# Layer norm, 2x2 matrix scan and a folded feed-forward on eight cores: weights laid out anew, bias split moved, queue and engine orders rewritten

### What is the reference?

```python
# per sequence x (2048 x 1024), layer norms without weights
xn = rms_norm(layernorm(x))
M = (xn @ W_m.T).reshape(T, 256, 2, 2); M = M / max(norm(M), 1e-6)
S[t] = M[t] @ M[t-1] @ ... @ M[0]            # prefix products over the 2048 tokens
h = (S @ v_vec).reshape(T, 512)
x = x + layernorm(x) + out_scale * (h @ W_proj.T)
z = layernorm(x)
x = x + tanh(z @ weight @ aux_weight1 @ aux_weight2 + bias)
```

### What was edited?

- `w123`, the product of all weights, lies over `w1` and no longer over W_m's tile; the third piece's second load of x goes over W_m's tile, W_proj's raw load over the first slot of x, the scale over `xn`.
- `w3` is loaded in four quarters, each as soon as the `fold1` that reads its place has ended, where before two halves waited for the last `fold1`.
- The split of the bias row into three bf16 rows moves from GpSimd to VectorE, in five steps between the statistics of the first pieces.
- The scale (0.5 MB) is loaded right behind the first piece of x; tile 3 of the second piece goes ahead of W_m.
- SyncE's queue mixes the turning transfers and the stores tile by tile.
- On VectorE each two-step operation of the tree is cut into its products and its sum, with other work put between some of them.
- The orders of all engines are new; `fold2` now lies among the last `scan_in`.

```diff
-SLOT2 = (1, 0, 2)
+SLOT2 = (1, 0)
+        w123 = nc.alloc_sbuf_tensor_at("w123", [128, 8, D], BF16, offset=xs_base + 2 * 16384).ap()
-        wpx = xs[:, 2]
-        scaleb = xs[:, 0, 0, :]
+        wpx = xs[:, 0]
-        w123 = nc.alloc_sbuf_tensor_at("w123", [128, 8, D], BF16, offset=ws_base).ap()
+        xthird = nc.alloc_sbuf_tensor_at("xthird", [128, 4, D], F32, offset=ws_base).ap()
+        scaleb = nc.alloc_sbuf_tensor_at("scaleb", [128, D], F32, offset=xn_base).ap()
...
# sync_program
+            e.dma_start(out=scaleb, in_=sb_d).then_inc(scale_in, 16)
+            load_wp()
+            for i in (0, 1, 2):
+                load_second(i)
-            turn(1)
-            store(0)
-            turn(2)
+            turn(1, 1)
+            store(0, 0)
+            turn(1, 2)
+            store(0, 1)
...
# pool_program
+            def load_w3(i):
+                wait_full(e, "f1", 2 * i + 1)
+                e.dma_start(out=w3[:, 2 * i:2 * i + 2, :],
+                            in_=w3_d[:, 2 * i:2 * i + 2, :]).then_inc(w3_in[i], 16)
-            for i in range(4):
-                e.dma_start(out=ws[:, i], in_=ws_d[i]).then_inc(ws_in[i], 16)
-            for jt in range(4):
-                e.dma_start(out=xs[:, SLOT1[1], jt, :],
-                            in_=x_v[1, :, jt // 2, jt % 2, :]).then_inc(x_in[1][jt], 16)
+            load_first(1, 3)
+            for i in (0, 1, 3, 2):
+                load_ws(i)
+            for jt in (1, 0, 2):
+                load_first(1, jt)
             load_w1(0)
             load_w1(1)
-            load_w2(0)
             load_first(2)
-            load_w2(1)
             load_w2(2)
             load_first(3)
-            load_w2(3)
-            split_bias()
+            for i in (3, 0, 1):
+                load_w2(i)
...
# tensor_program
+            turn(3, 2)
             fold1(7)
-            scan_in(2, 0, 0)
...
+            turn(3, 3)
+            scan_in(3, 0, 0)
+            fold2(0)
+            scan_in(3, 0, 1)
+            fold2(1)
+            scan_in(3, 1, 0)
+            fold2(2)
+            scan_in(3, 1, 1)
+            proj(0, 0)
+            fold2(3)
...
# vector_program
+            def split_bias(i):
+                bias, rest = brow[:, 0, :], brow[:, 1, :]
+                if i == 0:
+                    e.wait_ge(bias_in, 48)
+                    done["bias", i] = step(e.tensor_copy(bias3[:, :], bias))
+                    return
+                e.wait_ge(v_step, done["bias", i - 1])
+                if i == 1:
+                    done["bias", i] = step(e.tensor_tensor(rest[64:, :], bias[64:, :], bias3[64:, :],
+                                                           OP.subtract))
...
             stats_in(0, 0, 1)
+            split_bias(0)
...
-            up_half(0, 0)
-            norm_mul(0, 1)
-            up_half(0, 1)
+            norm_mul(0, 0)
+            norm_mul(0, 1)
+            up_half_mul(0, 0)
+            up_half_mul(0, 1)
+            up_half_add(0, 0)
+            up_half_add(0, 1)
```

More of the change, by code:

```diff
@@ L156, in build_nc @@
         w2_in = [sem(f"w2_in{i}") for i in range(4)]
-        w3_in = [sem(f"w3_in{i}") for i in range(2)]
+        w3_in = [sem(f"w3_in{i}") for i in range(4)]
         wpx_in, scale_in = sem("wpx_in"), sem("scale_in")
@@ L229, in sync_program @@
-            wait_full(e, "f1", 7)
-            e.dma_start(out=scaleb, in_=sb_d).then_inc(scale_in, 16)
[L231 to L237, removed]
-            turn(1)
-            store(0)
-            turn(2)
[L241 to L244, removed]
+                if q == 0:
+                    e.wait_ge(xn_ready, 12)
+                elif q == 1:
+                    e.wait_ge(wp_folded, 1)
+                else:
+                    wait_full(e, "m", 3, 1, 1)
@@ new lines, in load_second, with load_wp, turn @@
+                e.dma_start(out=(xs[:, SLOT2[q]] if q < 2 else xthird).rearrange(
+                    "p (par jj) d -> p par jj d", par=2), in_=x_v[q]).then_inc(x2_in[q], 16)
+            def load_wp():
+                e.wait_ge(xn_ready, 8)
+                e.dma_start(out=wpx, in_=wp_d).then_inc(wpx_in, 16)
+            def turn(q, jt):
+                n = 4 * q + jt
+                if q < 2:
+                    wait_full(e, "m", q + 2, 1, 1)
+                else:
+                    wait_full(e, "f", q - 2, jt)
+                e.wait_ge(xn2_ready, n + 1)
+                e.dma_start_transpose(
+                    out=xnT[:, q % 2, :, 128 * jt:128 * (jt + 1)],
+                    in_=xn[:, ring(n), :]).then_inc(tr[ring(n)], 16)
@@ new lines, in store @@
+            def store(q, jt):
+                e.wait_ge(y_ready, 4 * q + jt + 1)
+                e.dma_start(out=y_v[q, :, jt // 2, jt % 2, :],
+                            in_=xslot(q, jt)).then_inc(y_out[q], 16)
+            for jt in range(4):
+                load_first(0, jt)
+            e.dma_start(out=scaleb, in_=sb_d).then_inc(scale_in, 16)
+            load_wp()
+            for i in (0, 1, 2):
+                load_second(i)
+            for jt in range(4):
+                turn(0, jt)
@@ new lines, in sync_program @@
+            turn(1, 0)
+            turn(1, 1)
+            store(0, 0)
+            turn(1, 2)
+            store(0, 1)
+            turn(1, 3)
+            store(0, 2)
+            turn(2, 0)
+            turn(2, 1)
+            store(0, 3)
+            store(1, 0)
+            turn(2, 2)
+            store(1, 1)
+            turn(2, 3)
+            store(1, 2)
+            store(1, 3)
+            store(2, 0)
+            store(2, 1)
+            turn(3, 0)
+            store(2, 2)
+            turn(3, 1)
@@ L245, in sync_program @@
+            store(2, 3)
+            turn(3, 2)
+            store(3, 0)
+            turn(3, 3)
+            for jt in (1, 2, 3):
+                store(3, jt)
             for q in range(NQ):
@@ L286, in pool_program, with load_last @@
-            e.wait_ge(x_in[0][1], 16)
-            for i in range(4):
-                e.dma_start(out=ws[:, i], in_=ws_d[i]).then_inc(ws_in[i], 16)
-            for jt in range(4):
-                e.dma_start(out=xs[:, SLOT1[1], jt, :],
-                            in_=x_v[1, :, jt // 2, jt % 2, :]).then_inc(x_in[1][jt], 16)
+            def load_last():
+                e.wait_ge(scan_done, 3)
+                e.dma_start(out=xlast.rearrange("p (par jj) d -> p par jj d", par=2),
+                            in_=x_v[3]).then_inc(x2_in[3], 16)
@@ L318, in tensor_program @@
+            for i in range(4):
+                load_w3(i)
+            for n in range(4):
+                rstd2(n)
+            load_last()
+            for n in range(4, 16):
+                rstd2(n)
         def tensor_program(e):
@@ L351, in scan_in @@
                 mm.then_inc(sem_full("m", q, h, ep), 1)
[L353 to L358, removed]
             def fold1(eb):
@@ L376, in fold2 @@
                 if cb == 0:
-                    e.wait_ge(w3_in[0], 16)
-                    e.wait_ge(w3_in[1], 16)
+                    for i in range(4):
+                        e.wait_ge(w3_in[i], 16)
                     for eb in range(8):
@@ L424, in tensor_program @@
             e.wait_ge(id_in, 16)
-            for jt in range(0, 4):
+            for jt in range(4):
                 turn(0, jt)
@@ L430, in tensor_program @@
             scan_in(0, 1, 1)
-            for jt in range(0, 4):
+            for jt in range(4):
                 turn(1, jt)
-            fold1(0)
             scan_in(1, 0, 0)
-            fold1(1)
             scan_in(1, 0, 1)
-            fold1(2)
             scan_in(1, 1, 0)
@@ L441, in tensor_program @@
             turn(2, 1)
-            for eb in (3, 4, 5):
+            for eb in (0, 1, 2):
                 fold1(eb)
             turn(2, 2)
+            fold1(3)
+            fold1(4)
             turn(2, 3)
+            fold1(5)
+            scan_in(2, 0, 0)
             fold1(6)
-            fold1(7)
-            scan_in(2, 0, 0)
[L449 to L452, removed]
-            for jt in (1, 2, 3):
-                turn(3, jt)
-            scan_in(3, 0, 0)
-            scan_in(3, 0, 1)
-            scan_in(3, 1, 0)
-            scan_in(3, 1, 1)
-            for cb in range(0, 5):
-                fold2(cb)
-            proj(0, 0)
-            fold2(5)
-            proj(0, 1)
-            fold2(6)
-            proj(0, 2)
-            fold2(7)
-            proj(0, 3)
-            proj(1, 0)
+            scan_in(2, 0, 1)
+            turn(3, 0)
+            scan_in(2, 1, 0)
+            turn(3, 1)
+            scan_in(2, 1, 1)
+            turn(3, 2)
+            fold1(7)
+            turn(3, 3)
+            scan_in(3, 0, 0)
[7 more added lines that the diff above has]
+            fold2(3)
+            proj(0, 1)
+            fold2(4)
+            proj(0, 2)
+            fold2(5)
+            proj(0, 3)
+            fold2(6)
+            proj(1, 0)
+            fold2(7)
+            for jt in (1, 2, 3):
```

(321 more changed lines are left out.)

232 lines of the change are left out of this document (91 added, 141 removed), and 23 rows, old and new, of the table order.

### Where does the old version spend its time?

The page is one execution under the profiler, slowest core; times in us unless marked ns, Lnnn a source line. Parts: engine busy times, 40 slices in busy tenths (PEclk is TensorE's granted clock), DMA queues, the critical chain, the costliest instruction groups (busy, mean ns, idle before and its releaser), DMA issues.

```text
span 281.9 us, 3608 instructions; the slowest of 8 cores (271.4 to 281.9 us)
## 1 busy us (share of the span) xinstructions
PE 221.9 (79%) x1056; PEld 102.1 (36%) x1056; DVE 207.9 (74%) x329; ACT 168.6 (60%) x241; POOL 42.3 (15%) x64
## 2 busy tenths in 40 slices
PE   0059922499997789926999999999896799997980
PEld 0043402244453334413444444444342244443430
DVE  0660569999888999889999888899998269653221
ACT  2182557614499998993574447686586135878420
POOL 1370000592000010000000011123331103112000
PEclk9999995589999999975999999999999599999996
DMA  5899999999600008997300079512309940298397
GB/s 67 244 136 177 221 163 172 227 256 255 180 1 0 0 1 226 237 177 195 139 0 2 0 214 295 165 38 42 70 3 300 355 88 1 41 221 211 80 305 266
DMA packets 25850, 40.66 MB, mean 144 GB/s; under 512 B 17891, under 2 KB 17891, under 8 KB 25190
## 3 DMA queue, kind: packets, MB, share of 16 engines
q1 hardware_dynamic: 21648, 23.60, 30.8%
q0 software_dynamic: 3888, 16.78, 28.7%
q10 hardware_dynamic: 294, 0.05, 0.1%
HBM read 36.22 MB, written 8.39 MB: 158 GB/s over the span
## 4 chain that ended last, share of the span: by engine, by line
DVE 30%; PE 27%; DMA 18%; issue 14%; ACT 4%; POOL 2%; SPq 1%; DVEq 1%; ACTq 0%; POOLq 0%
DMA xs<-x 12%; PE ps L383 10%; PE ps L418 8%; DVE tmp L850 6%; DMA xnT<-xn 6%; PE ps L348 6%; DVE ab L848 3%; PE ps L398 3%; DVE P L848 2%; DVE tmp L895 2%; DVE sq L819 2%; DVE P L854 2%; DVE tmp L911 2%; DVE ab L854 1%; ACT bt L622 1%
## 5 line engine op out<-in xcount | busy, mean ns | idle before, releaser
L418 PE MATMUL ps<-w,xnT 128*128 128x512 bf16 x256 | 60.4, 391 | 6.1 <-DMA xnT<-xn 6.1
L348 PE MATMUL ps<-xnT,ws 128*128 128x512 bf16 x256 | 59.5, 393 | 4.8 <-ACT xnT L540 4.8
L334 PE MATMUL ps<-ident_sb,xn 128*128 128x128 bf16 x128 | 13.6, 271 | 35.5 <-ACT xn L520 34.9
L418 PEld LDWEIGHTS ps<-w,xnT 128*128 128x128 bf16 x256 | 25.5, 100 | 38.8 <-issue 10.6
L348 PEld LDWEIGHTS ps<-xnT,ws 128*128 128x128 bf16 x256 | 25.5, 101 | 37.0 <-issue 9.8
L369 PE MATMUL ps<-w,w 128*128 128x512 bf16 x128 | 30.2, 394 | 4.2 <-DMA w<-w_ffn 2.2
L398 PE MATMUL ps<-wpb,hT 128*128 128x512 bf16 x128 | 29.9, 379 | 0.0
L383 PE MATMUL ps<-w,w 128*128 128x512 bf16 x128 | 28.3, 379 | 0.0
L552 ACT ACTIVATE ab<-ps 128x1024 f32<-128x1024 f32 x16 | 16.3, 1021 | 19.8 <-PE ps L348 12.5
L622 ACT ACTIVATE bt<-ps 128x1024 f32<-128x1024 f32 x16 | 16.3, 1016 | 19.4 <-PE ps L418 19.4
L311 POOL TENSOR_SCALAR ve<-ss 128x1 f32<-128x1 f32 x16 | 6.4, 403 | 133.5 <-ACT xn L594 133.5
(11 more groups left out here) (78 smaller groups left out, 309.1 us busy)
## 6 DMA issues: line engine op xcount, KB each, us to landing
xs<-x SPq DMA_DIRECT2D x3, 2048.0 KB, 11.2
y<-xs SPq DMA_DIRECT2D x12, 512.0 KB, 5.3
xs<-x POOLq DMA_DIRECT2D x2, 2048.0 KB, 32.3
xs<-x SPq DMA_DIRECT2D x4, 512.0 KB, 10.2
ws<-w_scan POOLq DMA_DIRECT2D x4, 512.0 KB, 11.9
xs<-x POOLq DMA_DIRECT2D x4, 512.0 KB, 19.5
w<-w_ffn1t POOLq DMA_DIRECT2D x2, 1024.0 KB, 32.6
w<-w_ffn POOLq DMA_DIRECT2D x4, 512.0 KB, 41.1
```

What stands on the lines that cost most here:

```text
L334: mm = e.transpose(out[:, 128 * g:128 * (g + 1)], xn1[:, jt, 128 * g:128 * (g + 1)], ident[:, :])
L348: mm = e.matmul(pair("m", q, h, ep)[:, 512 * e2:512 * (e2 + 1)], ws[:, job, e2, g, :], xnT[:, q % 2, g, :], start=(g == 0), stop=(g == 7))
L418: mm = e.matmul(pair("f", q, jt)[:, 512 * c:512 * (c + 1)], xnT[:, q % 2, g, 128 * jt:128 * (jt + 1)], w123[:, g, 512 * c:512 * (c + 1)], ...
```

### What were the times without the change?

| | |
|---|---|
| median of 3 runs | 282.14 us (280.4 to 284.55) |
| the profiled execution | 283.41 us, span of the slowest core 281.9 us (cores 271.4 to 281.9) |
| TensorE matmul busy | 221.9 us, 79% |
| VectorE busy | 207.9 us, 74% |
| ScalarE busy | 168.6 us, 60% |
| GpSimd busy | 42.3 us, 15% |
| chain that ended last | VectorE 30%, TensorE 27%, DMA 18%, issue 14%, ScalarE 4%, GpSimd 2% |
| HBM | 36.22 MB read, 8.39 MB written |

### What did the forecast say?

Transfers set the pace before 40 us, then mostly VectorE to 208 us, then TensorE and a tail. Terms -6 -3 -4 +3 +2 = -8, plus some from the tail, made 282 - 10 = 272 us, range 262 to 282.

### What happened to the run time?

New time over old: 0.9496, so faster.

The changed kernel takes 268.77 us (median) where the kernel before, run beside it, takes 282.92 us: a ratio of 0.9496, 95% interval 0.9399 to 0.9593, so 5% faster. The profiled execution took 267.79 us, its slowest core 266.2 us (before 281.9).

The account below looks back on a forecast made before the run.

Parts of the forecast that it names:

- the bias split: VectorE's products and sums between 53 and 66 us: moving GpSimd's split to VectorE gives back 5.2 us, some 6 with smaller slowings.
- the fold jobs: TensorE's idle gaps ahead of the last turn and last piece's products: fold jobs there move work forward, worth about 4 us.
- the cut tree steps: VectorE's products and sums set apart skip some gaps of 0.1 to 0.2 us between dependent steps: an estimated 3 us.
- some from stores and turns mixed in the tail: Kernel's tail: an unsized gain from mixing stores and turns, added after the summed -8 on the way to 272 us.
- The first loads: Start of VectorE's chain: 0.5 MB of scale ahead of the second piece adds 2.7 us at 188 GB/s.
- The late third weights: Before the second fold: the last quarter of the third weights, asked for late, may stall TensorE about 2 us.
- The way to the slower side: Last piece's scan: late third weight holds it up, VectorE idles; 10 us plus later start gives 288 us; slower 0.13.

### Why was the prediction right, and which of its terms were not?

The change makes the kernel 5% faster, 282.92 to 268.77 us; 272 us was forecast, with a range of 262 to 282. The direction and the size held, and the bias split was read rightly. That the sum came within 3.2 us is partly luck: the largest single piece, 6.5 us, stood in it only as "some", 2 us, while 4 us were counted for the fold jobs and 3 us for the cut tree steps, of which the runs show less than half.

**The main causes.** Two parts of the change were shown alone on the old kernel. Moving the load of the last 2 MB of x from the ninth to the fifth step of the second norm in GpSimd's list takes the old kernel from 282.37 to 275.87 us, 6.5 us less. Moving the bias split from GpSimd to VectorE takes it from 282.37 to 277.86 us, 4.5 us less. Against them stand the new first loads, which cost some 1 to 3 us: with them as before, the changed kernel took 264.7 us on another chip, a ratio of 0.9455 to the kernel before and not 0.9496. The rest of the gain, some 4 to 6 us if the parts simply add (14.2 - 6.5 - 4.5 + 1 to 3), belongs to the new orders, the cut tree steps and the queue together and was not split by runs. The traces show two things in it. At the start of the last piece's products TensorE's granted clock is 1.00 on all cores of the four kernels timed with the new orders and 0.79 to 0.91 on those of the four with the old, which is worth some 1.7 us there (64 products in 15.63 us before, 63 in 13.97 us with the new orders). And the stretch between TensorE's end and the kernel's end is 5.5 us on the slowest core and not 8.0 (5.5 to 6.1 over all cores, 5.6 to 8.1 before).

**The load of the last 2 MB: not named.** The forecast read TensorE as busy behind 208 us and put "some from stores and turns mixed in the tail", 2 us, for everything there. But the old kernel's chain of waits held a turning transfer of 10.78 us where the median is 3.1, with TensorE waiting 4.64 us for it and then multiplying at a granted clock of 0.59 for the stretch. GpSimd had asked for 2 MB half a microsecond ahead. All eight cores of the old kernel's execution show a wait of 2.7 to 4.7 us there, and no core of the changed kernel shows one. Put back into the changed kernel, the late load costs 5.1 us (268.77 to 273.83), this time by another way: ScalarE waits 4.5 us for the ring of tiles that the slow turn holds, and TensorE then 2.70 us for the scan.

**The bias split: right.** The forecast took 6 us off VectorE's chain; in the trace it is 6.47 us of slowed operations, and alone it was worth 4.5 us at the end. GpSimd's five operations and the slowed ones of VectorE pair off exactly. The old kernel, GpSimd's timeline:

```profile
53.69 1.21 POOL L275 CAST bias<-brow 128x1024 bf16<-128x1024 f32 x1
55.04 2.92 POOL L277 TENSOR_TENSOR brow<-brow,bias 64x1024 f32<-64x1024 f32 x1
58.10 1.85 POOL L279 CAST bias<-brow 64x1024 bf16<-64x1024 f32 x1
60.09 2.92 POOL L281 TENSOR_TENSOR brow<-brow,bias 32x1024 f32<-32x1024 f32 x1
63.15 1.85 POOL L283 CAST bias<-brow 32x1024 bf16<-32x1024 f32 x1
```

They end at 54.90, 57.96, 59.95, 63.01 and 65.00 us. The five slowed operations of VectorE, of 2.72, 2.96, 1.87, 3.15 and 1.87 us, end at 55.99, 59.05, 61.02, 64.10 and 66.07: each 1.07 to 1.09 us behind, about what such an operation takes by itself (1.22 us with its start-up). So VectorE does not run slower beside GpSimd, it stands still until GpSimd's operation is over. (The first of the five is listed 0.42 us ahead of its GpSimd operation and still ends behind it; the starts do not show which came first.) The Trainium skill's page "SBUF — State Buffer", section "SBUF: two separate sides", calls the port pair that the two share an exclusive lock and no division of bandwidth; the trace agrees, with these five ends. In the first 25 us, where the steps now lie, VectorE has time: behind them it waits 14.48 us for x in the changed kernel.

**The first loads: right at the end, by another way.** The forecast took 2.7 us for the 0.5 MB of scale ahead of the second piece, and the runs put the price at some 1 to 3 us. The forecast left out that one tile of x now goes ahead of W_m too, and so ahead of the two tiles that VectorE needs first: its first statistics of the second piece start at 34.0 to 39.3 us over the cores of the changed kernel, and at 27.9 to 30.6 us with the first loads as before. Most of those 8 us or so are taken up again before the end. Scale and tiles were not tried apart.

**The place of the fold jobs: over-sized, and by another way.** 4 us were put on fold jobs filling TensorE's gaps. With the first three jobs of the second fold put back behind the last scan, the kernel took 269.31 us, no measurable difference. From 127 us on TensorE is nearly always busy in either order, so another order of the same jobs had no gap to fill. What the traces leave of the term is the `fold1` job that now lies between the last turns: TensorE waited 2.47, 3.01 and 2.19 us there before and waits once, 1.74 us, now, and the 64 products behind it run at the full granted clock, some 1.7 us shorter. This job was not tried alone.

**The late third weights: at most as forecast.** 2 us of stall were allowed for; TensorE idles 0.73 us ahead of the second fold on the slowest core, 0.6 to 1.8 us over the eight. The way to the slower side, a scan held up by these weights, did not come about.

**The cut tree steps: not seen, and open.** 3 us were put on gaps between dependent steps of VectorE. Two kernels on one chip, both with the old first loads and the bias split on VectorE, can be set side by side: with all the other parts of the change the last piece's products start at 122.77 us, and with the old orders up to that point at 122.96 us, 0.2 us apart on the slowest cores and 1.2 us by the medians of eight. What the cut steps give behind that point was not separated from the other orders.

**The parts are not independent.** The old kernel with the early load, the bias split on VectorE and the tile-by-tile queue took 274.1 us against 280.23, a ratio of 0.9764, where the first two alone multiply to 0.963. On the slowest core four stores, 2 MB, stand ahead of a turn of 9.58 us, and TensorE loses 5.4 us behind it.

### What carries over to other kernels?

Look in the chain of waits for a transfer that takes three times its own median. In these runs there was each time a bulk transfer asked for just before, twice on another queue and once on its own, and asking for the load four steps earlier made the old kernel 6.5 us faster. Keep loads and stores of megabytes away from the moments at which small transfers lie on the path, and look again after every reordering, since the collision moved with the orders here. Work of GpSimd on SBUF beside VectorE's operations on two SBUF tensors was paid by VectorE; it belongs where VectorE has time. And compare times and traces of kernels on the same chip, or by their ratios to one kernel timed on both: two chips were 2.7 us apart here, as much as some of the effects.

### What did the runs show of the hardware that was not expected?

- A turn of one tile (DMA, 3.1 us by the median) took 10.78 us behind a 2 MB load of another queue, 9.83 us in the changed kernel with that load put back, and 9.58 us behind four stores of 0.5 MB of its own queue.
- A wait of 2.7 to 5.2 us of TensorE cost more than itself: the products behind it took 6.19, 6.14 and 5.30 us where 3.62 is usual, and 3.54 where 1.89 is usual.
- With a `fold1` job of 3.62 us between TensorE's last turns, and one wait of 1.74 us behind them, the granted clock over the next 14 us was 1.00 on all cores; with waits of 2.47, 3.01 and 2.19 us between those turns it was 0.88 on that core, and 0.79 to 0.91 over all cores of the four kernels with that order.
- VectorE's operations on two SBUF tensors stood still until the GpSimd operation beside them was over, five times of five, and ended 1.07 to 1.09 us after it.
